# Tracking 34 extra matrix columns through the Householder steps instead of removing isolated nodes' shift in a turn of its own

## The edit

The removal turn is gone; all 16 turns take four Householder steps, and no turn takes a fifth. Instead of building the product of the reflectors, the matrix copy gets 34 more columns, which start as the unit vectors of the isolated nodes and are carried through steps 0 to 32: the matmuls of the rows and of the matrix copy and two ScalarE copies get 34 columns wider, GpSimd scales the new part of the row (`pool_z`), and TensorE adds one more product per step (`pe_shifted`). At step 32, in turn 8, those columns are transposed and their product with -0.9 takes the shift out. A second matmul of one column in every step (`pe_col`), which added a tiny constant, is replaced by a bias in the ScalarE copy behind it. In turn 9 the two BatchNorm aggregations stand in different places, each between two steps, and the first layer's last statistics are spread over that turn. VectorE computes `NORM2` ahead of the other work instead of in one function with it. The product V(1+X) has its own function. `kept_busy` is no longer called.

```diff
 POLISHED = (9, 11, 13, 15)
-STEPS_BEFORE = 32
+SHIFT_UNTIL = 32
+TRACKED = SHIFT_UNTIL + 2
...
-REMOVAL = STEPS_BEFORE // 4
-A_FIRST, B_FIRST, C_AT = 1, REMOVAL + 1, SWEEPS - 1
-A_PER, B_PER = TILES // REMOVAL, 3
+A_TURNS = 8
+A_FIRST, B_FIRST, C_AT = 1, A_TURNS + 1, SWEEPS - 1
+A_PER, B_PER = TILES // A_TURNS, 3
 FIN_BASE = 3 * OWN_T
...
+    k[1 + np.arange(HALF), C_FAINT + np.arange(HALF)] = FAINT
     k[:, C_RANKS:C_RANKS + len(SPLITS) + 1] = [1e8 ** (n + 1) for n in range(len(SPLITS))] + [1]
...
 def steps_of(turn):
 
-    if turn < STEPS_BEFORE // 4:
-        return list(range(4 * turn, 4 * turn + 4)) + [None]
-    if turn == STEPS_BEFORE // 4:
-        return [STEPS_BEFORE] + [None] * 4
-    first = STEPS_BEFORE + 1 + sum(5 if t in POLISHED else 4 for t in range(STEPS_BEFORE // 4 + 1, turn))
-    fifth = first + 4 if turn in POLISHED and first + 4 < HALF else None
-    return [first + n for n in range(4)] + [fifth]
-
-
-FRESH = (0, STEPS_BEFORE)
+    return range(4 * turn, 4 * turn + 4)
 
 
 def step_after(step):
 
-    return None if step is None or step in (STEPS_BEFORE - 1, HALF - 1) else step + 1
+    return None if step == HALF - 1 else step + 1
+
+
+def tracked_until(step):
+
+    return P + TRACKED if step <= SHIFT_UNTIL else P
 
 
...
 
         u_nat = sb("u_nat", [P, P])
-        u_t = sb("u_t", [P, P])
+        a_sb = sb("a_sb", [P, P + TRACKED])
+        u_t = a_sb[:, 0:P]
         hs = sb("hs", [P, 26])
         js = sb("js", [P, 12])
...
+        z_t, z_scaled = xs[0][0:TRACKED, 0, :], xs[0][0:TRACKED, 1, :]
+        rows_with_z = xs[1][0:1, :, :].rearrange("p a b -> p (a b)")
...
         def a_row(h):
-            return h_row(3, h)
+            return rows_with_z[:, h % 2 * E:h % 2 * E + P + TRACKED] if h <= SHIFT_UNTIL else h_row(3, h)
 
         def z_row(h):
             return h_row(4, h)
+
+        def z_step(h):
+            return rows_with_z[:, h % 2 * E + E - TRACKED:h % 2 * E + E]
 
...
+        h_y, h_a, h_ct, h_mat = bank[5][0:1, 0:P], bank[5][32:33, 0:P + TRACKED], part(5, 3 * P, 1), part(6, 0, P + TRACKED)
+        h_zt = bank[6][0:TRACKED, 2 * P:3 * P]
+        k_big, k_n, k_nt = part(5, 0, P), bank[6][0:HALF, 2 * P:2 * P + HALF], bank[6][0:HALF, 3 * P:3 * P + HALF]
...
+            def pe_v1(i):
+
                 mm(j_v1, ident, v_t, start=True, stop=False)
...
                 pe.wait_ge(s["h_c"], h + 1)
-                if h not in FRESH:
+                if h:
                     pe.wait_ge(s["h_scale"], 2 * h)
-                mm(h_ct, raw(h), before(h, FACTOR), start=True, stop=False)
-                mm(h_ct, con[0:1, C_TINY + P - 1 - k:C_TINY + 2 * P - 1 - k], ones[0:1, 0:1], start=False, stop=True).then_inc(s["h_ct"], 1)
+                mm(h_ct, raw(h), before(h, FACTOR), start=True, stop=True).then_inc(s["h_ct"], 1)
 
             def pe_rows(h):
 
...
                 k = h + 1
                 pe.wait_ge(s["h_col"], h + 1)
                 pe.wait_ge(s["h_copied"], h + 1)
-                mm(bank[5][:, k:P], pair[:, h:h + 2 * P - 1:2], a_sb[:, k:P], start=True, stop=True).then_inc(s["h_rows"], 1)
-                if h != STEPS_BEFORE - 1:
-                    mm(h_mat[:, k:P], ident, a_sb[:, k:P], start=True, stop=False)
+                n = tracked_until(h)
+                mm(bank[5][:, k:n], pair[:, h:h + 2 * P - 1:2], a_sb[:, k:n], start=True, stop=True).then_inc(s["h_rows"], 1)
+
+            def pe_matrix_again(h):
+
+                if h == HALF - 1:
+                    return
+                k, n = h + 1, tracked_until(h + 1)
+                mm(h_mat[:, k:n], ident, a_sb[:, k:n], start=True, stop=False)
+
+            def pe_again(h):
+
+                if h != SHIFT_UNTIL:
+                    pe_matrix_again(h)
+
+            def pe_shifted(h):
+
+                if h < SHIFT_UNTIL:
+                    pe.wait_ge(s["h_z"], h + 1)
+                    mm(h_mat[:, P:P + TRACKED], raw(h), z_step(h), start=False, stop=False)
+                if h == SHIFT_UNTIL:
+                    pe.wait_ge(s["basis_turned_sb"], 1)
+                    pe_matrix_again(h)
+                    mm(h_mat[:, h + 1:P], z_t[:, :], z_scaled[:, h + 1:P], start=False, stop=False)
 
...
+            def pe_shifted_turned(h):
+
+                if h != SHIFT_UNTIL:
+                    return
+                pe.wait_ge(s["h_z"], h + 1)
+                mm(h_zt, a_sb[:, P:P + TRACKED], ident, start=True, stop=False)
+                mm(h_zt, z_step(h), raw(h), start=False, stop=True).then_inc(s["basis_pe"], 1)
...
-            def pe_solve(n, done, level, levels):
-
-                pe.wait_ge(s["basis_n_sb"], done + level + 1)
-                if level:
-                    pe.wait_ge(s["basis_z_sb"], done + level)
-                z = solved[0:n, :] if level else kept[0:n, 1, :]
-                nn, nt = wy_n[0:n, 0:n], wy_n[0:n, HALF:HALF + n]
-                t = mm(k_big[0:n, :], nt, z, start=True, stop=True)
-                if level < levels - 1:
-                    mm(k_n[0:n, 0:n], nt, nn, start=True, stop=True)
-                    t = mm(k_nt[0:n, 0:n], nn, nt, start=True, stop=True)
-                t.then_inc(s["basis_pe"], 1)
-
-            def pe_basis(n, done):
-
...
-            def pe_removal_begun():
-
-                h = STEPS_BEFORE - 1
-                k = h + 1
-                pe.wait_ge(s["h_w"], h + 1)
-                mm(h_mat[:, k:P], ident, a_sb[:, k:P], start=True, stop=False)
-                mm(h_mat[:, k:P], p_row(h), w_row(h)[:, k:P], start=False, stop=False)
-                mm(h_mat[:, k:P], w_row(h), p_row(h)[:, k:P], start=False, stop=False).then_inc(s["h_rank"], 1)
-
-            def pe_removal():
-
-                pe.wait_ge(s["basis_iso"], 1)
-                mm(h_mat[:, STEPS_BEFORE:P], isolated_s[:, :], isolated_q[:, STEPS_BEFORE:P], start=False, stop=True)\
-                    .then_inc(s["basis_pe"], 1)
-
-            def pe_new_row():
-
-                h = STEPS_BEFORE
-                pe.wait_ge(s["h_copied"], h + 1)
-                mm(k_row[:, h + 1:P], ident[:, h:h + 1], a_sb[:, h + 1:P], start=True, stop=True).then_inc(s["basis_pe"], 1)
-
...
-                if i != B_FIRST:
-                    pe_rows(h0)
-                else:
-                    kept_fast(4, 2)
+                h0, h1, h2, h3 = steps_of(i)
+                pe_rows(h0)
+                pe_again(h0)
                 turn_ended(i - 1)
-                in_front_of_w(i)
+                hidden(a_before(i, 1), 0)
+                out(b_tile(i - 1, 1), 0)
                 pe_w(i)
+                pe_shifted_turned(h0)
                 pe_col(step_after(h0))
+                pe_shifted(h0)
                 pe_rank(h0)
                 pe_off(i)
                 pe_diagonals(i)
                 pe_rows(h1)
-                behind_second_rows(i)
+                pe_again(h1)
+                aggregate(a_tile(i, 0))
+                hidden(a_before(i, 1), 1)
+                out(b_tile(i - 1, 1), 1)
+                out(b_tile(i - 1, 2), 0)
                 pe_col(step_after(h1))
+                pe_shifted(h1)
                 pe_rank(h1)
                 pe_rows(h2)
-                behind_third_rows(i)
+                pe_again(h2)
+                aggregate(a_tile(i, 1))
+                hidden(a_tile(i, 0), 0)
+                out(b_tile(i - 1, 2), 1)
+                out(b_tile(i, 0), 0)
                 if i == C_AT:
                     kept_fast(9, 7)
                 pe_col(step_after(h2))
+                pe_shifted(h2)
                 pe_rank(h2)
                 if i == C_AT:
                     kept_fast(3, 7)
                 pe_turn(i)
                 kept_warm(i, E)
                 pe_rows(h3)
+                pe_again(h3)
                 pe_y(i)
+                pe_v1(i)
                 pe_y2(i)
-                behind_y(i)
+                hidden(a_tile(i, 0), 1)
+                out(b_tile(i, 0), 1)
+                if i == C_AT:
+                    l0_turned_begun(0)
                 weights_beside(i, 0)
                 pe_col(step_after(h3))
+                pe_shifted(h3)
                 pe_rank(h3)
                 pe_f(i)
                 if i == C_AT:
                     l0_turned(0)
                 kept_warm(i + 1, P)
                 if i in POLISHED:
-                    pe_rows(h4)
                     kept_warm(i + 1, E)
                     pe_v(i)
                     weights_beside(i, 1)
-                    pe_col(step_after(h4))
-                    pe_rank(h4)
                     if i == C_AT:
                         l0_turned_begun(1)
                         pe_split_signs()
-                        pe_kept_turned(HALF, 1)
+                        pe_kept_turned()
                     pe_gram(i)
                     if i == C_AT:
                         l0_turned(1)
-                        pe_kept_products(HALF, 1)
-
-            def removal_turn(i):
-
-                n = STEPS_BEFORE
```

(223 more changed lines are left out.)

308 lines of the change are left out of this document (75 added, 233 removed).

## The program it belongs to

```python
def _L0_gnn_ref(features, A, W1, b1, g1, be1, W2, b2, g2, be2):
    ...
    agg = jnp.einsum('nm,bmd->bnd', A_hat, features)
    x = agg.reshape(-1, d)
    h = jax.nn.relu(_batchnorm(x @ W1.T + b1, g1, be1))
    out = _batchnorm(h @ W2.T + b2, g2, be2)
    return out.reshape(b, n, -1)

def _L1_gnn_ref(features, A, W1, b1, W2, b2):
    deg = jnp.sum(A, axis=0) + jnp.sum(A, axis=1) - jnp.diagonal(A)
    d_inv_sqrt = jnp.where(deg > 0, jax.lax.rsqrt(deg), 0.0)
    L_norm = d_inv_sqrt[:, None] * (jnp.diag(deg) - A) * d_inv_sqrt[None, :]
    _, U = jnp.linalg.eigh(L_norm)
    agg = jnp.einsum('mn,bnd->bmd', U.T, features)
    h = jax.nn.relu(agg @ W1 + b1)
    return jnp.einsum('nm,bmd->bnd', U, h @ W2 + b2)
# layers 2 (graph attention) and 3 (GCN and windowed LSTM) follow
```

## The kernel as it stood

| | us |
|---|---|
| median of 3 runs | 475.01 (471.89 to 477.37) |
| profiled execution, span of the slowest core | 468.3 |
| spans of the 8 cores in it | 456.6 to 468.3 |

### Profiler output for the unedited kernel

The page is one execution under the profiler, slowest core; times in us unless marked ns, Lnnn a source line. Parts: engine busy times, 40 slices in busy tenths (PEclk is TensorE's granted clock), DMA queues, the critical chain, the costliest instruction groups (busy, mean ns, idle before and its releaser), DMA issues.

```text
span 468.3 us, 9032 instructions; the slowest of 8 cores (456.6 to 468.3 us)
## 1 busy us (share of the span) xinstructions
PE 417.0 (89%) x2396; PEld 323.2 (69%) x2396; DVE 324.3 (69%) x1421; ACT 276.8 (59%) x987; POOL 191.7 (41%) x601
## 2 busy tenths in 40 slices
PE   1899999999999799979989999999989998998994
PEld 1688777677677565858756666676767785957983
DVE  4777899878888742695768757865875666534555
ACT  2755676766666623455677647765545553367674
POOL 0256767766676600454555645654550000000110
PEclk9998999989999955785999969987999999999998
DMA  7980000000000000000000000000000000000001
GB/s 172 281 228 7 2 2 2 1 2 2 1 2 1 2 1 1 0 2 2 1 2 0 4 1 2 0 3 1 2 1 1 2 0 1 2 0 0 2 1 45
DMA packets 6914, 9.17 MB, mean 20 GB/s; under 512 B 672, under 2 KB 3664, under 8 KB 6864
## 3 DMA queue, kind: packets, MB, share of 16 engines
q1 hardware_dynamic: 6626, 8.44, 6.4%
q10 hardware_dynamic: 238, 0.16, 0.5%
HBM read 8.02 MB, written 0.52 MB: 18 GB/s over the span
## 4 chain that ended last, share of the span: by engine, by line
PE 49%; POOL 13%; DVE 11%; ACT 10%; issue 8%; SPq 7%; DMA 0%; POOLq 0%; DVEq 0%; ACTq 0%
PE bank L1170 5%; PE bank L552 4%; SPq L417 3%; PE bank L542 3%; POOL reflectors L1775 3%; PE bank L1178 2%; PE bank L694 2%; PE bank L704 2%; SPq L420 2%; PE bank L715 2%; PE bank L532 2%; PE bank L963 2%; POOL h_rows_sb L1757 2%; POOL hv L1765 2%; PE bank L695 2%
## 5 line engine op out<-in xcount | busy, mean ns | idle before, releaser
L694 PEld LDWEIGHTS bank<-hv,reflectors 1*128 1x128 f32 x122 | 18.9, 194 | 34.1 <-issue 17.1
L1839 POOL COPY hid_t<-feat_t 128x128 f32<-128x128 f32 (+1 forms) x10 | 4.3, 463 | 91.6 <-DVE feat_t L2474 91.6
L1775 POOL TENSOR_SCALAR reflectors<-h_rows_sb,hv 1x127 f32<-1x127 f32 (+31 forms) x64 | 35.3, 551 | 6.0
L542 PE MATMUL bank<-at,w_t 128*128 128x512 f32 x64 | 37.3, 668 | 0.0
L1757 POOL TENSOR_SCALAR h_rows_sb<-h_rows_sb,hv 1x126 f32<-1x126 f32 (+60 forms) x61 | 33.0, 541 | 2.7 <-DVE h_rows_sb L2151 0.2
L704 PE MATMUL bank<-u_t,pair 128*128 128x127 f32 (+62 forms) x126 | 28.1, 307 | 6.0 <-ACT u_t L1470 6.0
L1751 POOL TENSOR_TENSOR hv<-reflectors,hv 1x1 f32<-1x1 f32 x62 | 11.5, 186 | 50.6 <-DVE hv L2147 45.1
L704 PEld LDWEIGHTS bank<-u_t,pair 128*128 128x128 f32 x126 | 22.1, 212 | 12.0 <-ACT pair L1463 8.5
L1685 ACT ACTIVATE hid_t<-bank,gate_b 128x128 f32<-128x128 f32 (+3 forms) x72 | 26.2, 423 | 6.9 <-PE bank L1178 4.0
L715 PE MATMUL bank<-h_rows_sb 1*128 1x127 f32 (+61 forms) x124 | 28.0, 307 | 1.8 <-DVE h_rows_sb L2120 1.6
L694 PE MATMUL bank<-hv,reflectors 1*128 1x1 f32 x122 | 24.2, 265 | 4.0 <-DVE reflectors L2113 4.0
(11 more groups left out here) (432 smaller groups left out, 1290.4 us busy)
## 6 DMA issues: line engine op xcount, KB each, us to landing
con<-in_constants SPq DMA_DIRECT2D x1, 579.5 KB, 4.3
out<-x SPq DMA_DIRECT2D x2, 256.0 KB, 2.3
w_nat<-in_L_gnn_W SPq DMA_DIRECT2D x2, 128.0 KB, 7.4
e_int<-in_L_gnn_src ACTq DMA_DIRECT2D x1, 128.0 KB
l_w<-in_L_gnn_W SPq DMA_DIRECT2D x2, 64.0 KB
wg<-in_L_gnn_Wg SPq DMA_DIRECT2D x2, 64.0 KB
adj_n<-in_adj SPq DMA_DIRECT2D x1, 64.0 KB, 4.7
x<-in_x SPq DMA_DIRECT2D x4, 0.5 KB, 10.9
```

The costliest lines, as they stand in the source:

```text
L542: mm(l0_mid[k][:, :], w_t[:, WB_W1 + k, :], at[n % 2][:, :, :], start=True, stop=True).then_inc(s["l0_hid"], 1)
L694: mm(h_ct, raw(h), before(h, FACTOR), start=True, stop=False)
L1775: pool.tensor_scalar(reflectors[:, h % 4, 1, k:P], pv(h)[:, k:P], scalar(h, LIVE), None, ALU.mult)\
```

## On the chip

Run time went down by 3.7%.

| | before | after |
|---|---|---|
| median | 475.17 us (471.89 to 477.37) | 456.72 us (454.66 to 460.21) |
| ratio, with its 95% interval | | 0.9631 (0.9563 to 0.9699) |
| profiled execution, span of the slowest core | 468.3 us | 452.8 us |
| spans of the 8 cores in it | 456.6 to 468.3 us | 444.6 to 452.8 us |
| mean granted clock of the profiled core | 0.921 | 0.944 |

The change took 18.5 us off; 23 had been forecast.

What follows compares the result with a forecast made beforehand. No single engine bounds the kernel; the serial loop of Householder steps through a busy TensorE queue does. Sum: 475 - 14 - 1 - 5.5 - 4 - 4.5 + 6.5 = 451.5, rounded to 452 us; range 443 to 463.

Steps and rivals of the forecast that it cites:

- The removal turn gives 14 us and 1 more beside it: Turn 8: 32.59 us replaced by an ordinary turn plus the shift's removal, some 18.5; 14 saved, 1 more where it meets turn 7.
- the five-level solve: In the removal turn before the change: said to leave TensorE waiting, hence 32.59 us at a granted clock of 0.63.
- Turn 9 falls to 22 us, 5.5 less: Turn 9, 27.43 us: loses its fifth step, the inherited slow clock and 1.90 us of aggregations, now hidden; 5.5 us saved.
- a slow clock that turn 9 inherits from the removal turn: Turn 9, at a granted clock of 0.69: losing this was one part of the 5.5 us saving.
- Turns 11 and 13 give 2 us each: Without the fifth step's update ahead of V'V, the polish starts about 1.5 us earlier, the next turn too; 4 us saved.
- The dropped one-column matmul gives 0.15 us a step, in the later steps alone: TensorE, 30 later steps where nothing replaces the matmul: some 0.15 us a step, 4.5 us saved in all.
- Tracking costs 0.2 us a step, 6.5 in all: Steps 0 to 32: extra narrow product, GpSimd scaling and 34 columns cost 0.2 us net a step, 6.5 us in all.
- to stay near 17.7 us: The early turns, turn 1 among them, were forecast to keep their length of about 17.7 us.

## Review

### Why the forecast got the direction and the range, and where its sum was off

The kernel went from 475.17 to 456.72 us, 18.5 less; 452 had been forecast (443 to 463), 23 less.

**The main cause is the removal turn (turn 8, which took the shift of the isolated nodes out), and more of its loss was the clock than its work.** Averaged over the cores, turn 8 went from 29.6 to 20.4 us, which is 9.2 of the 15.1 us by which the last turn starts earlier. At the end of turn 7 TensorE had nothing to do for 2.49 us, because VectorE waited 2.13 us for GpSimd's last work of step 31; then the granted clock fell to 0.50 (1.2 GHz), and on five of eight cores it stayed there for 27 us. With nine spare matmuls in that hole the kernel before took 464.15 us (ratio 0.9785, 0.9687 to 0.9884), and its removal turn 23.2 us. So of the 9.2 us some 6.4 are the clock (29.6 - 23.2) and 2.8 the turn's work (23.2 - 20.4), an estimate, as the clock is not quite full in either. The Trainium skill ("TensorE: Matmul & The Clock Gate", Part 1, The HAM clock gate) says that the array runs at 1.2 GHz after it was idle and at 2.4 GHz once it has been busy. The fall agrees with that (0.34 us busy in 2, then clock 0.50). The return does not: on core 0 the clock stayed at 0.50 while TensorE was counted busy for 21.32 of 22.00 us, and the measurement decides.

**The second cause is the one-column matmul that is gone from every step.** With it put back, and the bias that replaced it taken out, the changed kernel took 465.28 us, 8.6 more; the two intervals are apart (0.9749 to 0.9904 against 0.9563 to 0.9699). Of this, 2.1 us are in turn 8, so the 8.6 and the 9.2 above overlap and can't be added up.

**The third is the three fifth steps.** With them put back into turns 9, 11 and 13 of the changed kernel each of those turns took 2.3 to 2.8 us more, and turn 14 was at the lower clock again on seven of eight cores (20.6 against 18.4 us on average). The last turn gives about 3 us back, as it has fewer steps, and the kernel took 460.44 us, 3.7 more, with an interval that overlaps the change's own.

Against these stands the tracking of the 34 columns, which costs 10.3 us: without it the changed kernel took 446.41 us.

Step by step:

- *The removal turn gives 14 us and 1 more beside it.* Right in size for the profiled core (turns 7 and 8: 51.15 to 38.28 us, 12.9 less), too much for the average core (9.6), as three of the eight cores had not been at the low clock all through. The reason given, that the five-level solve leaves TensorE waiting, was wrong: TensorE was busy for 31.85 of the turn's 32.59 us, and the clock fell in the hole before it.
- *Turn 9 falls to 22 us, 5.5 less.* This is the term that failed most: it took 25.6 us on both the profiled core and average, where 27.0 on average was before. One reason given was a slow clock that turn 9 inherits from the removal turn; it does not. On the profiled core the clock was back at 1.00 when turn 9 started and fell again inside it, and with the removal turn at full clock (the hole filled) turn 9 still took 26.4 us. The two aggregations (1.02 us each) did go between steps, but the four ReLU pieces that hang on them then stood in a row on ScalarE ahead of the copies of V, and TensorE waited 2.79 us for those. With two of the pieces moved behind the copies and two into turn 10, turn 9 took 22.0 us and the kernel 454.06. A second wait of TensorE in turn 9, 2.29 us for VectorE, in which the clock falls to 0.50 on the profiled core, is there with and without that move; filling it was not tried, so what it costs is open.
- *Turns 11 and 13 give 2 us each.* Under-sized: 22.2 and 22.6 became 19.4 and 19.2. The mechanism (V'V no longer behind a fifth step) is seen, since V'V now starts 1.63 us after the product of V, where it was 2.76. That is 1.1 us and not the forecast 1.5; TensorE's queue is shorter too, with 20.67 us busy in turn 11 before and 17.46 after. Turns 12 and 14 gave 2.8 us together, which the forecast did not have: three cores had been at a granted clock of 0.81 there.
- *The dropped one-column matmul gives 0.15 us a step, in the later steps alone.* The term (4.5) was too small: 8.6 us were measured. At full clock a turn gets 0.2 to 0.5 us longer with it, 0.05 to 0.13 a step, in the early turns too; turns 8 and 10 get 2 us longer, at a lower clock. The bias that replaced it lengthened the ScalarE copy from 255 to 346 ns. The Trainium skill ("ScalarE: Activation LUTs", What ACT_TABLE_LOAD costs) states that each pointer operand of 128 x 1 adds about 93 ns to such an instruction; the 91 ns here agree.
- *Tracking costs 0.2 us a step, 6.5 in all.* The total was too low and the place wrong. It cost 10.3 us, but without it the ordinary turns at full clock were only 0 to 0.3 us shorter: 2.3 us are in turn 8, where the shift comes out, and 3.3 in turn 1, which the forecast took to stay near 17.7 us and which now spends 3 to 20 us at the low clock. Another 1.5 us are in turn 10, which has no tracking and ran at a higher clock in that run, so they may be no cost of the tracking.

The terms as listed also add up to 452.5 us, not to the 451.5 that the forecast gives. That the total came so near is in part luck: the gains of the removal turn and of turn 9 were forecast some 9 us too large together and the cost of the tracking 4 us too small, and most of that was made up by the matmul, turns 11 and 13, and turns 12 and 14, which gave 4, 2 and 3 us more than forecast.

What stays open: why the clock falls inside turn 9, in the kernel before and in the changed one. Turns 12 and 14 at full clock took 17.9 us before and 18.1 after, although the matmul's removal alone is worth 0.3 us; so something else costs about 0.5 us a turn. With the fifth steps back turn 12 took 17.7 us, so most of it seems to come with their absence; which wait it is wasn't traced. Why the tracking prolongs the slow stretch in turn 1, which the kernel before had too in a short form (clock 0.90 on seven cores), wasn't traced to one wait.

### What to carry to other kernels

A turn that shows a granted clock of 0.5 must be judged by what happened just before the fall: look for an idle stretch of TensorE there, and try to fill that before the slow part itself is rewritten. Here nine spare matmuls in a 2.49 us hole brought 10.8 us, over half of the rewrite's 18.5. When work is moved to fill gaps, follow what hangs on it: the aggregations were hidden, but the ReLU pieces behind them landed in front of the copies that the chain needed.

### What the runs showed of the hardware that was not expected

In one execution of one program the cores differ in the clock: the removal turn took 23.1 us on one core and 33.4 on another. After the same fall, behind the same 2.49 us hole, the clock came back after 3.4 us on three cores, and on five it stayed at 0.50 for 27 us, with TensorE counted busy in nearly all of that time (21.32 of 22.00 us on one of them). Costs of single instructions multiply through this: the restored one-column matmul is worth 0.2 to 0.5 us a turn at full clock, and 2 us in turn 8, where the granted clock went from 0.92 to 0.85 with it.
